# A graph layer with routed experts in tiles of 125 nodes in place of 128, with padded row transfers and another order of the tail

## The edit

Tiles hold 125 nodes (100 tiles, 50 pairs) and a list has 18 columns in place of 19. The tile number is no longer a shift of the node number; it is a product and a shift. Products, norms and routing run over 125 partitions. The sends, takes and residual transfers still run over 128: the slot table has places behind the expert buffer for the three rows that hold no node, the table for the takes has zeros there, and the padding is filled at the start. Loads of x and stores of the result are two transfers, of 112 and 13 rows. There are 149 groups. The last pair works off two groups in place of four, so 28 stand in the tail. There the last pair's norms, scores and routing come beside the first three groups, in place of the first six; the routing computes the slots first and the gates behind them. Six pairs in place of 12 are taken before the last part's sends, and the finals are spread otherwise over the groups. The widths of the views (`[:, ...]` to `[0:R, ...]`) are left out below where nothing else changes; `route` is split into `choose`, `place` and `gates`.

```diff
@@ -83,9 +83,10 @@
     EPS = 1e-5
 
 
-    TILES = ceil_div(N, P)
+    R, EVEN = 125, 112
+    TILES = N // R
     PAIRS = TILES // 2
-    LAST = N - (TILES - 1) * P
+    assert TILES * R == N and TILES % 2 == 0 and TILES <= P
 
...
+    TILE_SCALE, TILE_SHIFT = 8389, 20
+    assert all(n * TILE_SCALE >> TILE_SHIFT == n // R for n in (0, R - 1, R, N - R, N - 1)) and R * TILE_SCALE - (1 << TILE_SHIFT) >= 16
+    assert 2 * N * (R * TILE_SCALE - (1 << TILE_SHIFT)) < 2 * R * TILE_SCALE
     NOBUCKET, NODES, EARLY = 127, 1 << 14, 2 * RC
-    assert N <= NODES - 2 * P
+    assert N <= NODES - 2 * P and NOBUCKET * R + R <= NODES
...
-    CPT = 19
+    CPT = 18
     CAP = CPT * P
     FREE = CAP - SL
 
...
-    PART_PAIRS = [6, 8, 8, 8, 7, 7, 5]
+    PART_PAIRS = [6, 8, 8, 8, 8, 7, 5]
     PARTS = [(sum(PART_PAIRS[:i]), sum(PART_PAIRS[:i + 1])) for i in range(len(PART_PAIRS))]
     assert PARTS[-1][1] == PAIRS
 
     def groups_of(a, b):
-        real = 2 * (min(b * 2 * P, N) - a * 2 * P)
-        return (real + NE * (GT - 1)) // GT
+        return (2 * (b - a) * 2 * R + NE * (GT - 1)) // GT
 
     NG = [groups_of(*part) for part in PARTS]
     G0 = [sum(NG[:i]) for i in range(len(PARTS) + 1)]
...
-    TAIL_GROUPS = list(range(g, GROUPS))
-    RING, YR, OR = 11, 9, 12
+    TAIL_GROUPS = STEP_GROUPS[-1][2:] + list(range(g, GROUPS))
+    STEP_GROUPS[-1] = STEP_GROUPS[-1][:2]
+    RING, YR, OR = 12, 9, 12
...
         LAST_PAIR = PAIRS - 1
-        T0G, TAILS = TAIL_GROUPS[0], len(TAIL_GROUPS)
-        TOKENS_AT, ROUTER_AT, COUNT_AT, ROUTED_AT = 1, 2, 5, 6
-        TAKES_FIRST = 12
+        TAILS = len(TAIL_GROUPS)
+        TAKES_FIRST = 6
 
         def finals_by(n):
 
-            return min(max(0, min((3 * n - 1) // 2, TAKES_FIRST), (3 * n - 6) // 2), PARTS[-2][0])
+            return min(max(0, min(2 * (n - 3), TAKES_FIRST)) + max(0, (n - 7) * 13 // 8), PARTS[-2][0])
...
-                    sp.dma_start(xpair[:, 2 * h, :], x[(TILES - 2) * P:(TILES - 1) * P, :]).then_inc(s_x_ld[h], 16)
-                    sp.dma_start(xpair[0:LAST, 2 * h + 1, :], x[(TILES - 1) * P:N, :]).then_inc(s_x_ld[h], 16)
-                else:
-                    sp.dma_start(xpair[:, 2 * h:2 * h + 2, :], x_tiles[:, 2 * p:2 * p + 2, :]).then_inc(s_x_ld[h], 16)
+                for a, b in ((0, EVEN), (EVEN, R)):
+                    sp.dma_start(xpair[a:b, 2 * h:2 * h + 2, :], x_tiles[a:b, 2 * p:2 * p + 2, :]).then_inc(s_x_ld[h], 16)
 
...
                 r = j % OR
                 sp.wait_ge(s_res_st[j % 2], 16 * (j // 2 + 1))
                 if j >= OR:
-                    sp.wait_ge(s_out_st[r], 16 * (j // OR))
+                    sp.wait_ge(s_out_st[r], 32 * (j // OR))
                 sp.dma_start(out_ring[:, 2 * r:2 * r + 2, :], res_tiles[:, 2 * j:2 * j + 2, :]).then_inc(s_fetch_ld[r], 16)
...
                     load_group(g)
             for g in TAIL_GROUPS[:2]:
                 load_group(g)
-            sp.wait_ge(s_agg, TILES)
...
@@ -497,20 +491,30 @@
                     store_final(j)
                     if OR <= j + OR - STORED < PAIRS:
                         load_final(j + OR - STORED)
+            sp.wait_ge(s_agg, TILES)
+            for j in range(OR // 2):
+                load_final(j)
+            load_group(TAIL_GROUPS[2])
+            store_residual(LAST_PAIR)
+            load_group(TAIL_GROUPS[3])
+            for j in range(OR // 2, OR):
+                load_final(j)
             for n in range(TAILS):
                 finish_pairs(finals_by(n), finals_by(n + 1))
-                if n + 2 < TAILS:
+                if 4 <= n + 2 < TAILS:
                     load_group(TAIL_GROUPS[n + 2])
             finish_pairs(finals_by(TAILS), PAIRS)
             for r in range(OR):
                 uses = ceil_div(PAIRS - r, OR)
-                sp.wait_ge(s_out_st[r], 16 * uses + (16 if LAST_PAIR % OR == r else 0))
+                sp.wait_ge(s_out_st[r], 32 * uses)
 
 
         @block.gpsimd
...
             q.memset(ident[:, :], 0.0)
             q.memset(ones[:, :], 1.0)
 
@@ -522,10 +526,10 @@
             q.affine_select(out=ident[:, :], in_=ident[:, :], compare_op=ALU.not_equal, fill=1.0,
                             base=0, pattern=[[-1, P]], channel_multiplier=1)
 
-            q.affine_select(out=real_row[:, :], in_=ones[:, 0:1], compare_op=ALU.is_gt, fill=0.0,
-                            base=LAST, pattern=[[0, 1]], channel_multiplier=-1)
             own(q.affine_select(out=lower[:, :], in_=ones[:, :], compare_op=ALU.is_gt, fill=0.0,
                                 base=0, pattern=[[1, P]], channel_multiplier=-1))
+            q.memset(back[:, :, :], 0)
+            own(q.iota(slot[:, :, :].rearrange("p t k -> p (t k)"), pattern=[[P - R, 2 * TILES]], base=SLOTS - R, channel_multiplier=1))
             pool.sem_inc(s_pool_const, 1)
 
...
                         for k in range(2):
-                            n = LAST if j == LAST_PAIR and t == 1 else P
                             q.indirect_dma_start(
                                 out=expert_in[:, :],
-                                out_offset=bass.IndirectOffsetOnAxis(ap=slot[0:n, 2 * j + t, k:k + 1], axis=0),
-                                in_=tok_ring[0:n, ring(j) + t, :], in_offset=None,
+                                out_offset=bass.IndirectOffsetOnAxis(ap=slot[:, 2 * j + t, k:k + 1], axis=0),
+                                in_=tok_ring[:, ring(j) + t, :], in_offset=None,
                                 compute_op=ALU.bypass).then_inc(s_sent[part], 16)
 
             for p in range(PAIRS):
...
                 for t in range(2):
-                    n = LAST if j == LAST_PAIR and t == 1 else P
                     for k in range(2):
                         q.indirect_dma_start(
-                            out=y_ring[r][0:n, 2 * t + k, :], out_offset=None, in_=expert_out[0:G0[part_of(j) + 1] * GT, :],
-                            in_offset=bass.IndirectOffsetOnAxis(ap=slot[0:n, 2 * j + t, k:k + 1], axis=0),
+                            out=y_ring[r][:, 2 * t + k, :], out_offset=None, in_=expert_out[0:G0[part_of(j) + 1] * GT, :],
+                            in_offset=bass.IndirectOffsetOnAxis(ap=back[:, 2 * j + t, k:k + 1], axis=0),
                             compute_op=ALU.bypass).then_inc(s_fetched[r], 16)
 
             def answered(groups):
...
             dve.wait_ge(s_src_ld, 16 * 2)
-            step(v.tensor_single_scalar(word0[:, 0:n], src_raw, 9, ALU.arith_shift_right))
+            scaled = part0
+
+            step(v.tensor_scalar(scaled, src_raw, float(TILE_SCALE), None, ALU.mult))
+            step(v.tensor_single_scalar(word0[:, 0:n], scaled, TILE_SHIFT + 2, ALU.arith_shift_right))
             dve.sem_inc(s_digits, 1)
             v.tensor_copy(hi4[:, 0:EARLY, :], word0[:, 0:EARLY, None].broadcast_to([P, EARLY, 2]))
-            step(v.tensor_scalar(spare[:, 0:n], src_raw, 7, DIGITS - 1, ALU.arith_shift_right, ALU.bitwise_and))
+            step(v.tensor_scalar(spare[:, 0:n], scaled, TILE_SHIFT, DIGITS - 1, ALU.arith_shift_right, ALU.bitwise_and))
             v.tensor_scalar(shift[:, 0:n], spare[:, 0:n], 6.0, None, ALU.mult)
             step(v.tensor_scalar(word1[:, 0:n], spare[:, 0:n], 6.0, 127.0, ALU.mult, ALU.add))
             step(v.tensor_single_scalar(word1[:, 0:n], word1[:, 0:n], 23, ALU.logical_shift_left))
             dve.sem_inc(s_digits, 1)
             v.tensor_copy(weight[:, 0:EARLY, :], words_f[1][:, 0:EARLY, None].broadcast_to([P, EARLY, 2]))
-            step(v.tensor_single_scalar(spare[:, 0:n], src_raw, 7, ALU.arith_shift_right))
+            step(v.tensor_single_scalar(spare[:, 0:n], scaled, TILE_SHIFT, ALU.arith_shift_right))
             dve.sem_inc(s_digits, 1)
             v.tensor_copy(hi[:, 0:EARLY, :], spare[:, 0:EARLY, None].broadcast_to([P, EARLY, 2]))
             dve.wait_ge(s_pool_const, 1)
...
                             ALU.mult, ALU.add)
-            step(v.tensor_scalar(falling[:, :], iota_row[:, 0:NE], -1.0, float(NE), ALU.mult, ALU.add))
+            step(v.tensor_scalar(falling[:, :], iota_row[0:R, 0:NE], -1.0, float(NE), ALU.mult, ALU.add))
             for c in range(2 * BC, RC, 2 * BC):
                 v.tensor_copy(slot_no[:, c:c + 2 * BC, :], slot_no[:, 0:2 * BC, :])
 
-            def encode(done, src_, dst_, w_, out0, out1, t0, t1):
-
-                v.tensor_scalar(t0, src_, P - 1, 16, ALU.bitwise_and, ALU.logical_shift_left)
+            def encode(done, row_, dst_, w_, out0, out1, t1):
+
                 v.tensor_scalar(t1, w_, 3, 0x1F800000, ALU.logical_shift_right, ALU.bitwise_and)
                 done(v.tensor_scalar(out0, w_, 3, 0x1FFF0000, ALU.logical_shift_left, ALU.bitwise_and))
-                v.scalar_tensor_tensor(out1, dst_, NODES | 0x20000000, t0, ALU.bitwise_or, ALU.bitwise_or)
+                v.scalar_tensor_tensor(out1, row_, 16, dst_, ALU.logical_shift_left, ALU.bitwise_or)
```

(162 more changed lines are left out.)

75 lines of the change are left out of this document (28 added, 47 removed).

## What the kernel has to compute

```python
def reference(x, src, dst, edge_weight, gnn_W, gnn_b, gamma, beta, Wr, br, W1, b1, W2, b2):
    HW = layernorm(x) @ gnn_W
    msgs = edge_weight[:, None] * HW[dst]
    x = x + segment_sum(msgs, src, 12500) + gnn_b
    t = layernorm(x)
    xn = (t - mean(t)) * rsqrt(var(t) + 1e-5) * gamma + beta
    logits = xn @ Wr + br                       # 12500 x 8
    top_vals, top_idx = top_k(logits, 2)
    w = softmax(top_vals)
    y = 0
    for e in range(8):
        h = gelu(xn @ W1[e] + b1[e])
        y = y + (h @ W2[e] + b2[e]) * (w of e where e is among the two, else 0)
    return x + y
```

## The kernel as it stood

| | |
|---|---|
| measured, median of 3 | 3438.13 us (3436.27 to 3444.58) |
| profiled execution | 3438.56 us, its span 3436.7 us |
| PE, DVE, ACT, POOL busy | 2540.7, 1713.5, 781.2, 2336.9 us |
| sort, 0 to 430 us | DVE busy 417.19 us |
| 800 to 2200 us | POOL busy 1063.93 us in 1104 instructions; PE busy 1032.27 us, granted clock 0.85 |
| 3000 to 3150 us | PE busy 49.17, 48.19 and 47.03 us of each 50; POOL 37.81, 37.93 and 36.10 |
| 3250 to 3400 us | POOL busy 37.86, 38.05 and 38.12 us of each 50 |

### Its profile

How to read it: one execution, slowest core, us unless ns; L and a number is a source line. 1 busy time by engine, 2 the same in 40 slices (tenths; PEclk the granted TensorE clock), 3 DMA queues, 4 the chain that set the end, 5 groups by cost and what they waited for, 6 DMA issues and landing times.

```text
span 3436.7 us, 43551 instructions
## 1 busy us (share of the span) xinstructions
PE 2540.7 (74%) x13562; PEld 2187.5 (64%) x13562; DVE 1713.5 (50%) x4625; ACT 781.2 (23%) x1728; POOL 2336.9 (68%) x2396
## 2 busy tenths in 40 slices
PE   5888862545458776689866898679886888598894
PEld 5777762434357665578655777568775777487773
DVE  9999993343334343344443444434452444333444
ACT  3444420000012121122211222122221222123231
POOL 2333336777777777777777777777777777776477
PEclk8999986767689888899978999889998998899997
DMA  4555504444345443455534555445554555456687
GB/s 139 177 173 176 173 19 121 139 142 143 109 138 163 139 147 124 143 163 156 163 128 138 162 161 160 133 143 170 163 153 137 164 148 157 132 170 190 184 278 240
DMA packets 355716, 529.14 MB, mean 154 GB/s; under 512 B 65547, under 2 KB 279201, under 8 KB 355537
## 3 DMA queue, kind: packets, MB, share of 16 engines
q0 software_dynamic: 112288, 299.43, 29.0%
q1 hardware_dynamic: 190515, 176.17, 16.7%
q10 hardware_dynamic: 52734, 51.35, 4.5%
HBM read 379.43 MB, written 147.30 MB: 153 GB/s over the span
## 4 chain that ended last, share of the span: by engine, by line
POOL 56%; issue 25%; DVE 9%; PE 8%; DMA 1%; ACT 0%; ACTq 0%; SPq 0%; DVEq 0%; POOLq 0%
POOL U L586 49%; POOL expert_in L598 6%; PE ps L1455 3%; PE ps L1442 3%; DVE U L790 2%; DVE U L782 1%; PE ps L1392 1%; POOL U L627 1%; DVE small L733 1%; DMA U<-expert_in 1%; DVE U L700 1%; DVE U L1049 0%; DVE U L752 0%; DVE U L788 0%; DVE U L757 0%
## 5 line engine op out<-in xcount | busy, mean ns | idle before, releaser
L586 POOL DMA_INDIRECT U<-features,U x1862 | 1789.5, 961 | 573.1 <-issue 566.4
L1392 PE MATMUL ps<-U 128*128 128x256 f32 x3724 | 957.7, 423 | 630.2 <-DMA U<-features,U 630.0
L1392 PEld LDWEIGHTS ps<-U 128*128 128x128 f32 x3724 | 796.6, 216 | 779.6 <-DMA U<-features,U 649.2
L1455 PE MATMUL ps<-U 128*128 x2352 | 541.9, 384 | 21.6 <-ACT U L1230 16.8
L1442 PE MATMUL ps<-U 128*128 128x256 f32 x2352 | 534.4, 380 | 17.6 <-DVE U L947 15.7
L894 DVE TENSOR_SCALAR U<-iota_row,U 128x128 f32<-128x128 f32 x1862 | 487.9, 360 | 25.2 <-PE ps L1392 24.1
L1442 PEld LDWEIGHTS ps<-U 128*128 128x128 f32 x2352 | 447.2, 190 | 82.4 <-DVE U L947 21.8
L1455 PEld LDWEIGHTS ps<-U 128*128 128x128 f32 x2352 | 438.2, 191 | 90.6 <-issue 36.4
L1230 ACT ACTIVATE U<-ps,U 128x256 f32<-128x256 f32 x588 | 241.3, 471 | 947.6 <-PE ps L1442 947.0
L947 DVE COPY U<-ps 128x512 f32<-128x512 f32 x147 | 101.5, 690 | 620.8 <-PE ps L1282 616.6
L539 POOL DMA_INDIRECT edge_lists<-U,list_at x128 | 164.9, 1289 | 357.4 <-issue 215.4
(11 more groups left out here) (150 smaller groups left out, 1915.7 us busy)
## 6 DMA issues: line engine op xcount, KB each, us to landing
expert_in<-zeros SPq DMA_DIRECT2D x74, 512.0 KB, 6.0
U<-expert_in SPq DMA_DIRECT2D x147, 256.0 KB, 4.0
expert_out<-U ACTq DMA_DIRECT2D x147, 256.0 KB, 3.1
U<-features,U POOLq DMA_INDIRECT x1862
U<-in_b SPq DMA_DIRECT2D x147, 128.0 KB, 3.7
residual<-U SPq DMA_DIRECT2D x49, 256.0 KB, 3.8
U<-residual SPq DMA_DIRECT2D x49, 256.0 KB, 5.3
U<-in_x SPq DMA_DIRECT2D x25, 500.0 KB
```

Of the source, the lines that this page charges most:

```text
L586: q.indirect_dma_start(out=gathered[:, s * CPT + c, :], out_offset=None, in_=features[:, :], in_offset=bass.IndirectOffsetOnAxis(ap=src_ro ...
L1392: last = mm(ps[:, AGG + s, 0:D], onehot_w[:, s * CPT + c, :], gathered[:, s * CPT + c, :], start=(c == 0), stop=(c == CPT - 1))
L1455: last = mm(ps[:, YB, j * D:(j + 1) * D], hT[:, k, j * P:(j + 1) * P], W2_all[:, bass.ds(e * (KH * D) + k * D, D)], start=(k == 0), stop=( ...
```

## A guess before measuring

It took GpSimd's list of row transfers to bound the kernel after the sort. 3438.1 - 78.4 (gathers) + 10.2 (sends and takes) - 11 (tail waits) + 5 (start) = 3364 us, range 3348 to 3388.

## Timing with the edit

Change in run time: -2.5%.

The changed kernel takes 3354.2 us (3353.04 to 3354.29, 4 runs) against 3439.8 us for the kernel before in the same comparison: a ratio of 0.975, 95% interval 0.973 to 0.977, or 85.6 us less. The profiled execution took 3354.13 us, its span is 3352.2 us.

A forecast was written before the change was run, and what follows sets the result against it.

The forecast's parts named there:

- The product of count and cost: Between sort and tail: 1800 gathers in place of 1862, -62 x 1.265 = -78.4 us.
- half of 10.2 us back for the four sends: Two more tiles bring 4 sends and 4 takes, +10.2 us in all, set down by halves in gathers' stretch and tail.
- a wait for the last routing: In the tail: less cover before the last sends, mostly paid by earlier routing; some 20 us in place of 28.0.
- waits for the finals: In the tail: finals, 13 in 8 groups, keep pace with the takes, removing most of 13.2 us.
- together -11 us: The prediction's total for the changed waits in the tail, for the last routing and the finals.
- TensorE has slack against GpSimd: Two more expert groups lie on TensorE, which was said to have slack; no time was added for them.
- The start: Before the first gather: extra passes for the tile number, one-hot over 100 tiles and padding fill, +5 us together.
- the two passes more and one fewer: At the start: one more integer and one more combining pass, 1.0 + 1.9 us, against 1.0 saved.
- The fill of padding: At the start: a fill on GpSimd stands ahead of the constants; part of the +5 us, no size of its own.
- The one-hot over 100 tiles: At the start, in the sort: the one-hot over 100 tiles costs about 2 us more.
- The price that the prediction took for sends and takes: In the tail on GpSimd: 192 takes and 20 sends at about 1.27 us each.
- The strongest way to the other side: In the sort: a list outgrows its room and the fallback takes the time to some 20,000 us; slower given 0.04.

## Review

### Why the prediction was right, and where its terms were off

The main cause of the gain of 85.6 us is GpSimd's shorter list of transfers. Its 1862 gathers of 1.265 us each fill the stretch between the sort and the tail, with 176 sends among them; the change leaves 1800, and that stretch went from 2581.8 to 2514.6 us, 67.2 of the 84.5 us between the two spans. With one gather per tile put back (19 record columns on tiles of 125 nodes, 1900 gathers) the same stretch took 2643.7 us, 1.29 us for each of the 100 further gathers, and the kernel was slower than before (ratio 1.010). The product of count and cost was forecast as -78.4 us, with half of 10.2 us back for the four sends in this stretch, so -73.3. It measured 6.1 us less. Of these the sends account for 3.3 us (180 at 993 ns in place of 176 at 975), the gathers for 1.6 (1.2662 us in place of 1.2653), and the waits for 1.2, with a new one of 1.8 us for a tile sum. Why a send costs 18 ns more was not tried.

The prediction named the second part of the gain, the tail, and sized it wrongly. It forecast a wait for the last routing of 20 us in place of 28.0, and most of the 13.2 us of waits for the finals gone, but then wrote "together -11 us". The parts named make about -20 by themselves. Measured: the routing wait is 15.8 us, the finals' wait 0.6, a 2.8 us wait for the last tile sum is gone and one of 1.7 us for a group's store is new, 18.1 us in place of 44.0. With the old order of the tail put back on the 125-node tiles the waits were 48.1 us and the ratio 0.983 in place of 0.975, 28 us. So the tail order carries about a third of the gain when it is taken back alone; against the kernel before, the tail is 21.4 us shorter, since its four further takes cost 5 us. That the sum of 3364 us came within 10 us of the measured 3354 is in part luck: the tail gave 15.5 us more than forecast and the start cost 2.5 us less, and against that the gathers' stretch gave 6.1 us less and the end took 1.6 us more.

GpSimd's waits are one reading of the tail, and TensorE's are another. The chain that ended last runs there mostly over TensorE's two large products of the groups, 46% of the stretch before as after, and over GpSimd's takes for 8.5% and 4.5%. TensorE's idle time between its products in the tail was 39.0 us before, 25.4 after, and 40.3 with the old order put back. So the new order shortened both engines' waits at once; the runs price it as a whole and do not say which of its parts earned it.

Filling the 15.8 us that are still waited for the routing brought nothing. Taking 9 pairs in place of 6 ahead of the last sends cut that wait to 3.4 us, and the wait for the last group's result grew from 1.7 to 14.3 us, at a ratio of 0.9754 against 0.9749. The groups and GpSimd's takes end together. The prediction said that TensorE has slack against GpSimd; that holds between the gathers, where TensorE waits 604.3 us for gathered rows, and not in the tail.

The start was forecast at +5 us and measured +2.5: the two passes more and one fewer delayed the first sort round by 2.5 us. The fill of padding takes 4.3 us on GpSimd, but no wait of VectorE for it shows in the chain, so that share of the term was nothing. The one-hot over 100 tiles is 0.03 us longer each, 1 us over 32 rounds where 2 were forecast. It does not show in the +2.5: the last round was 4.2 us later (one-hot at 507.70 us in place of 503.54), and 1.7 us of that were won back between it and the first gather.

What the prediction did not speak of, but for its filling at the start, is the padding, and the gain hangs on it. With sends and takes over 125 partitions in place of 128 each occupied GpSimd for 0.25 us more, and the kernel was no faster than before (ratio 1.002). With only the direct transfers (loads of x, residuals, stores of the result) over 125 partitions it took 128 us more than the changed kernel (1.012): TensorE waited 115.3 us for the loads of groups in place of 12.2, and GpSimd's waits in the tail grew from 18.1 to 138.9. With both it took 181 us more (1.028). Tiles of 125 nodes with the row transfers as they fall would have been a loss of 2.8%. The price that the prediction took for sends and takes, that of 128 rows, was right only because the change kept them at 128 rows. The Trainium skill, "DMA: Bandwidth & Descriptors", section "Why a DMA increments its semaphore by 16 and not by 1", says that a transfer is spread over the largest number of DMA engines up to 16 that divides the slowest dimension of both its sides, with an exception for some direct copies that GpSimd issues. Worked out by that rule, 128 or 112 partitions go over 16 engines and 125 over 5. No run here shows the number of engines. The runs agree in direction: the landing of a send between the gathers grew from 2.4 to 3.8 us with only the sends and takes over 125 rows, and SyncE's residual load from 0.39 to 2.31 us on its queue with only the direct ones.

The strongest way to the other side, a list that outgrows its room, did not come about: GpSimd's last sort transfer is followed by the first gather within 8 us, with no slow path between. TensorE's clock is no part of the cause between the gathers: its granted clock there was 0.86 before and 0.87 after, and TensorE waited for gathered rows 630 us before and 604 after. In the tail the granted clock was 0.90 before, 0.94 after and 0.90 with the old order put back. It fell where TensorE idled: before, it was 1.00 up to 3150 us and 0.87 from 3200 to 3250, with TensorE 37.2 us busy of 50. An estimate from the rows: some 480 products of the experts' second layer at 388 ns in place of 394 and 120 transposes at 281 in place of 297 are 5 us of TensorE's time, so the clock followed the new order and is a small part of its worth.

### What to carry to other kernels

Where one engine's list of transfers fills a stretch, count the transfers: each one taken away is worth its busy time and its issue time, here 1.27 us, and a tile a little smaller can save one in nineteen. When a smaller tile changes the row count of the other transfers, price that too: here 125 rows cost more than the smaller tile brought, while 128 with padding, or 112 and 13 in two transfers, kept the gain. No other count was tried. A wait seen on the busiest engine is worth its length only until the next engine's end, so look for who ends just behind it before moving it.

### What the runs showed of the hardware beyond what was expected

A send or take of 125 rows of 1 KB occupied GpSimd for 1.21 to 1.24 us, and one of 128 rows for 0.96 to 0.99, in kernels that differ in nothing else. The packets of GpSimd's queue rose from 109,696 to 141,696 for the 400 transfers, 80 more for each:

```profile
q0 software_dynamic: 109696, 292.63, 29.9%
```

```profile
q0 software_dynamic: 141696, 291.85, 30.2%
```

The first line is of the changed kernel, the second of the one with sends and takes over 125 rows (queue, packets, MB, share of 16 engines).

In a busy tail, with the direct transfers over 125 rows, a residual load held SyncE's queue for 2.3 us at the median and 5.4 us at most, where one of 128 rows held it for 0.39 and 1.2. A store of the result held it for 0.38 us at the median and 4.8 at most (0.37 and 0.57 for each of the two of 112 and 13 rows), and even the load of a group, which was left at 128 rows, for up to 4.8 us in place of 0.41.
